# Eight-head attention with a routed layer on either side: VectorE's group work and combination late in the step, GpSimd's diagonals last

## The reference, cut to what the change touches

`B` is 32 sequences of `T` = 128 tokens with `D` = 128. The change acts in the seventh layer (attention, 8 heads of 64) with the sixth's combination ahead of it and the eighth's dispatch behind it.

## Time and profile before

| | |
|---|---|
| measured time, median of 3 | 1832.01 us (1831.49 to 1834.94) |
| span of the profiled execution | 1828.9 us |
| PE / DVE / ACT / POOL busy in the whole span | 81% / 71% / 53% / 47% |
| PE busy from 1480 to 1520 us, 1600 to 1640 us | 40.00 of 40, 38.90 of 40 |
| DVE busy in the same stretches | 33.39, 33.23 of 40 |
| POOL busy in the same stretches | 20.42, 24.91 of 40 |
| DVE aggregation (L2245, L275) | 170 and 171 ns each |
| DVE normalization for the router (L2257) | x32, 36.6 us idle before it, released by POOL rsD |
| granted TensorE clock, 1440 to 1720 us | 1.00 |

### The profile page before, as it was taken

One profiled execution on the slowest core, in us unless ns is written; L12 is line 12 of the kernel. 1 busy time (PEld: TensorE's weight loads), 2 busy tenths in 40 slices (PEclk: granted clock), 3 DMA queues, 4 the chain that ended last, 5 costly groups with the idle time before them and its releaser, 6 DMA issues. The chain is left out here.

```text
span 1828.9 us, 37607 instructions
## 1 busy us (share of the span) xinstructions
PE 1480.1 (81%) x11614; PEld 1149.2 (63%) x11614; DVE 1300.8 (71%) x4152; ACT 975.6 (53%) x2017; POOL 855.7 (47%) x1432
## 2 busy tenths in 40 slices
PE   5999948966998998888885888888666999999830
PEld 3666638955777777555553555555466898888630
DVE  4999952267877776688875888888555688887522
ACT  2888835556343333577772877788433444444310
POOL 2456653375100000233325777898545555665426
PEclk9999978989899999699995999999878899999975
DMA  6777126611000000000000000000075000000043
GB/s 209 239 259 249 42 68 207 184 49 37 1 2 1 1 1 1 7 9 9 9 3 1 1 2 1 6 9 7 23 208 174 14 14 14 20 21 18 25 141 89
DMA packets 60977, 108.56 MB, mean 59 GB/s; under 512 B 11716, under 2 KB 49749, under 8 KB 59989
## 3 DMA queue, kind: packets, MB, share of 16 engines
q1 hardware_dynamic: 54644, 93.67, 16.3%
q0 software_dynamic: 6144, 12.60, 2.3%
HBM read 89.72 MB, written 52.17 MB: 78 GB/s over the span
## 5 line engine op out<-in xcount | busy, mean ns | idle before, releaser
L717 DVE TENSOR_REDUCE parts<-PS 128x8 fp32r<-128x1024 f32 x192 | 234.2, 1220 | 42.8 <-PE PS L463 38.7
L955 ACT ACTIVATE P<-PS 128x1024 f32<-128x1024 f32 x192 | 198.3, 1033 | 67.3 <-PE PS L478 67.2
L932 ACT CAST qS<-PS 32x512 fp32r<-32x512 f32 x384 | 220.9, 575 | 8.3 <-PE PS L430 4.9
L1799 DVE SCALAR_TENSOR_TENSOR X<-PS,wt,X 128x128 f32 (+1 forms) x480 | 134.5, 344 | 46.2 <-PE PS L1642 39.9
L1931 ACT ACTIVATE P<-PS,w_f_b 128x512 f32<-128x512 f32 x128 | 88.0, 687 | 143.1 <-PE PS L1623 141.3
L279 POOL TENSOR_TENSOR ve<-mv,eps_t 128x1 f32<-128x1 f32 x160 | 31.7, 198 | 265.2 <-DVE mv L275 262.5
L1642 PEld LDWEIGHTS PS<-w_f_w,P 128*128 128x128 f32 x1024 | 129.6, 192 | 39.9 <-issue 28.0
L1642 PE MATMUL PS<-w_f_w,P 128*128 128x128 f32 x1024 | 141.5, 282 | 13.8 <-DVE X L1799 12.0
L430 PE MATMUL PS<-ident_r,parts 128*128 128x128 f32 x768 | 126.7, 293 | 30.2 <-issue 25.8
L478 PE MATMUL PS<-qS,kS 128*128 128x512 f32 x384 | 147.2, 438 | 1.0 <-ACT P L955 0.8
L430 PEld LDWEIGHTS PS<-ident_r,parts 128*128 128x128 f32 x768 | 105.8, 201 | 54.4 <-issue 43.2
(11 more groups left out here) (303 smaller groups left out, 4283.7 us busy)
## 6 DMA issues: line engine op xcount, KB each, us to landing
P<-in_f_blob SPq DMA_DIRECT2D x12, 578.0 KB
Y<-in_f_blob SPq DMA_DIRECT2D x11, 578.0 KB
ctxT<-in_ctxT SPq DMA_DIRECT2D x128, 48.0 KB
tok<-hs SPq DMA_DIRECT2D x46, 128.0 KB, 3.1
hs<-yo SPq DMA_DIRECT2D x46, 128.0 KB, 4.0
P<-in_f_blob SPq DMA_DIRECT2D x12, 450.0 KB
Y<-in_f_blob SPq DMA_DIRECT2D x11, 450.0 KB
w_f_w<-in_f_w SPq DMA_DIRECT2D x2, 1024.0 KB, 5.6
```

The lines of the kernel that those rows point to most:

```text
L717: e.tensor_reduce(parts[:, it.s, 0, 8 * half:8 * half + 8, 3, 0], S_ps[:, :, :].rearrange("p i (j t) -> p (i j) t", t=T), AXX, ALU.max)\
L932: m = e.copy(qS[r, it.s % 2, :, j, :], TP[0][r, :].rearrange("p (g t) -> p g t", g=4))
L955: e.activation(P[:, it.s % 2, 8 * half:8 * half + 8, :].rearrange("p h t -> p (h t)"), ST_ps[:, :, :].rearrange("p j n -> p (j n)"), ACT.E ...
L1799: m = e.scalar_tensor_tensor(out=X_s, in0=rows, scalar=wt[:, b, s, x:x + 1], in1=X_s, op0=ALU.mult, op1=ALU.add)
```

```diff
@@ attention8, vector @@
                 for item in unrolled(last):
-                    if pre and (it := item(0)):
-                        pre["combine"](e, it)
                     if it := item(0 + lead):
-                        if pre and isinstance(it.n, int) and it.n == B - 1:
-                            e.wait_ge(pre["s_comb"], pre["combined"](B))
+                        if pre:
+                            e.wait_ge(pre["s_comb"], pre["combined"](it.n + 1))
                         stats(e, it, pre is not None)
-                    if post:
-                        if it := item(O + post["STATS"]):
-                            e.wait_ge(s_done, at(s_done, it.n + 1))
-                        post["v_rows"](e, item, O)
+                    if post and (it := item(O + post["STATS"])):
+                        e.wait_ge(s_done, at(s_done, it.n + 1))
+                        post["v_stats"](e, it)
                     if it := item(5 + lead):
                         v_residual(it)
                     if post:
                         post["v_route"](e, item, O)
+                        if it := item(O + post["STATS"]):
+                            post["v_aggregate"](e, it)
                     if it := item(2 + lead):
                         v_low(it)
                     if it := item(1 + lead):
                         norm(e, it, h[:, it.s, :])
+                    if post and (it := item(O + post["NORM"])):
+                        post["v_norm"](e, it)
+                    if pre and (it := item(0)):
+                        pre["combine"](e, it)
+                    if it := item(0 + lead):
+                        aggregate(e, it)
                     if it := item(4 + lead):
                         v_heads(it, 0)
                     if it := item(2 + lead):
                         v_max(it)
                     if it := item(4 + lead):
                         v_heads(it, 1)
-                    if it := item(0 + lead):
-                        aggregate(e, it)
+                    if post:
+                        post["v_groups"](e, item, O)
@@ attention8, pool @@
                 for item in unrolled(last if post else 2):
+                    if post:
+                        if it := item(O - lead + post["STATS"]):
+                            post["g_rsqrt"](e, it)
+                        post["g_scatters"](e, item, O - lead, 1)
                     if pre and (it := item(0)) and it.n + 2 < B:
                         pre["gather"](e, it.n + 2)
                     if it := item(1):
                         g_bias(it)
+                    if it := item(0):
+                        rsqrt(e, it)
                     if it := item(2):
                         g_diagonals(it)
-                    if it := item(0):
-                        rsqrt(e, it)
-                    if post:
-                        post["g_route"](e, item, O - lead)
@@ routed @@
                 if not rms and (it := item(O + STATS)):
                     v_aggregate(e, it)
+                v_groups(e, item, O)
+
+            def v_groups(e, item, O):
                 if last_of(item(O + SELECT)):
                     v_largest(e, item(O + SELECT).g)
...
+            def g_scatters(e, item, O, lag):
                 for s in range(RING):
-                    it = item(O + PLACE + 1 + s)
+                    it = item(O + PLACE + 1 + s + lag)
                     if last_of(it) and it.g < GROUPS - 1:
                         g_scatter(e, Item(it.g, s))
```

More of the change, by code:

```diff
@@ L2455, in g_route @@
                     g_rsqrt(e, it)
+                g_scatters(e, item, O, 0)
+            def g_scatters(e, item, O, lag):
                 for s in range(RING):
-                    it = item(O + PLACE + 1 + s)
+                    it = item(O + PLACE + 1 + s + lag)
                     if last_of(it) and it.g < GROUPS - 1:
@@ L2602, in routed @@
                         pe_read_by_a=pe_read_by_a, pe_read_by_v=pe_read_by_v, pe_turn=pe_turn, pe_logits=pe_logits,
-                        pe_positions=pe_positions, v_start=v_start, v_rows=v_rows, v_route=v_route,
+                        pe_positions=pe_positions, v_start=v_start, v_rows=v_rows, v_groups=v_groups, v_stats=v_stats, v_aggregate=v_aggregate,
+                        v_norm=v_norm, NORM=NORM, g_rsqrt=g_rsqrt, g_scatters=g_scatters, v_route=v_route,
                         g_route=g_route, a_route=a_route, a_squares=a_squares, ahead=lambda e: None, sync=sync, tensor=tensor, vector=vector, gpsimd=pool, scalar=scalar,
```

## The result

The kernel got slower: 1840.62 us (median of 20 runs, 1835.14 to 1843.74) against 1833.72 us (20 runs, 1828.21 to 1839.17), a ratio of 1.0038 with a 95% interval of 1.0029 to 1.0047. That is 7 us. The profiled execution has a span of 1836.2 us against 1828.9 us.

A forecast was written before the change was run, and what follows sets the result against it. TensorE was taken to bound the stage; 9 to 16 us from full steps, 1 to 2 from the first six and 0 to 2 from group work, start and tail within 1, gave 1845 us, between 1834 and 1855.

The forecast's parts named there:

- 0.75: VectorE, projection to first half of heads: normalization, combination and two aggregations add 1.0 us, about 0.75 us with overlap.
- the tail: Behind the last residual: start and tail were said to stay within 1 us.
- what bounds the step: Steady step: TensorE bounds it; VectorE's additions, less 0.1 to 0.2 us slack, make it 9.05 + 0.6 = 9.65 us.
- The first six intervals: The six steps before the router starts: said to give 1 to 2 us.
- The hold-up: VectorE's combination, where GpSimd delays it: up to 0.3 us more a step.
- group work beside GpSimd's diagonals: Groups whose VectorE work now runs beside GpSimd's diagonals: another 0 to 2 us.
- TensorE bounds the stage: The 32 residuals' stage: TensorE sets the time, VectorE costs only about 0.24 us a step, chiefly with group work.
- the savings ahead of the residual: VectorE before the residual: shortening the 1.53 us combination and removing the 1.13 us reciprocal root wait frees mostly slack.
- the 9.29 us a step: Old step between residuals, held against 9.65 us: 0.36 to 0.65 us over some 24 full steps, 9 to 16 us.
- A perfect order: VectorE's cost of about 0.24 us a step, chiefly with group work: removing it would give back some 7 us.

The follow-up runs named there:

- late groups alone: The kernel before the change, with only VectorE's group part (choice, places, weights) moved to the end of its step: 1829.43 us against 1835.12, ratio 0.9971.
- GpSimd's list as before: The kernel after the change, with GpSimd's whole list in its old order and the scatters without the lag: 1845.46 us, ratio 1.006 against the kernel before.

## Why the forecast of a slower kernel was right, and its size too large

The prediction was 1845 us, 1834 to 1855 us, with a chance of 0.78 of slower; measured were 1840.62 us, 7 us above before.

**The main cause of the outcome** is that the change put the router's normalization, the combination and two aggregations into the one stretch of VectorE's step that TensorE waits for, from the residual, which takes up the output projection, to the first half of the heads. In the median of the full steps (intervals 3 to 26 between the 32 residuals) this stretch grew from 2.86 to 3.50 us, 0.64 us where 0.75 was forecast, and the steps without place work (`v_place`, once in four steps) grew from 9.13 to 9.65 us in the mean. With the normalization and the combination moved behind the heads, and nothing else, the kernel took 1831.05 us instead of 1840.62. With the normalization done twice in that stretch it took 1849.05 us, with it done twice behind the heads 1841.86 us. What the two aggregations cost no run shows by itself.

In the two profiled executions the account is: 26 steps without place work cost 11.1 us more, five with it 7.3 us less, and the tail from the last residual to the last scatter 3.5 us more. That makes 7.3 us, the difference of the spans (the 0.4 us more ahead of the first residual and the 0.4 us less behind the last scatter cancel).

**Right: what bounds the step.** The step was said to go from 9.05 to 9.65 us, up to 0.3 us more where GpSimd holds up the combination. Full steps took 9.45 to 9.75 us, with singles up to 10.1. The first six intervals together grew by 2.2 us, a little over the 1 to 2 that was said. The hold-up was there: 0.55 us instead of 0.29 in 8 of 32 combinations. The 0 to 2 us more that group work beside GpSimd's diagonals was to cost didn't come: steps with place work took 9.58 us, no more than the others.

That TensorE bounds the stage was only half true. The profile page shows it busy 40.00 of 40 us between 1480 and 1520 us before the change, yet what was added to VectorE's stretch came out in the time: 0.64 us more in it made a step without place work 0.52 us longer. After the change the second normalization there took 0.26 us from start to start and made full steps 0.24 us longer (9.64 to 9.88). Before the change the two engines were nearly level. The Trainium skill says in "Perfetto Trace Analysis", section "Identifying the Most-Contended Engine", that matmul busy time is no good measure of how near TensorE is to its limit, because its instructions are pipelined; by that rule the full 40.00 doesn't show that TensorE alone set the step, and the trace agrees, since VectorE's 0.64 us more cost 0.52 us.

**Right: the savings ahead of the residual were mostly slack.** The combination's 1.53 us became 0.29 and the 1.13 us wait for the reciprocal root went; in return VectorE waits 68.7 us instead of 8.5 for the projection.

**Wrong: the old step that the new one was held against.** The failing term is the 9.29 us a step, the mean over all 31 intervals. That mean takes in short ones, 8.8 to 9.0 us in the first four and 8.9 down to 7.3 us in the last four. It was held against 9.65 us for a full step, over some 24 steps beside the first six, which was to give 9 to 16 us. Behind the first six, the full steps (intervals 7 to 26) took 9.54 us before and 9.66 us after: the new step was met, and the difference was 0.13 us a step, not 0.36, in sum 2.6 us. The five intervals behind them (27 to 31) were counted as full steps too, but they got 1.0 us shorter. So these 25 intervals cost 1.6 us instead of 9 to 16.

**Wrong with it: the gain in the steps with place work was taken too small.** A perfect order was to give back some 7 us in all, by the same mean. Each of the five steps with place work stood 1.9 us above its neighbours, 9.4 us in all, and gave back 1.5 us, from 11.04 to 9.58: 7.3 us. With the late groups alone the kernel before took 1829.43 instead of 1835.12 us. With the groups put back ahead of the residual in the changed kernel it still took 1840.42 us, so there either of the two moves, late groups or the emptied front, is enough.

**Wrong: the tail.** It was to stay within 1 us and grew by 3.5 us. At the last residual 13 scatters of 1.26 us were left instead of 11. One is the lag of a GpSimd iteration: with the groups ahead of the residual and without the lag 12 were left and the tail was 1.3 us shorter. The other fits the router's aggregation, which now stands behind the residual, so that GpSimd waits 5.03 us for it and holds back the scatter behind it in its list. With the aggregation ahead of the residual 11 were left and the tail was 1.1 us shorter again, but in an execution whose clock fell ahead of the last residual, so this share isn't clean. With the groups alone put back ahead of the residual the tail was 0.7 us shorter. These are 3.1 of the 3.5 us, from one profiled execution each, and the shares needn't add up in another order: with late groups alone on the kernel before, again at the lower clock, the tail was 18.42 us with 12 scatters left, as long as after the whole change (18.45).

The errors ran against each other: the steps were to cost some 13 us and cost 3.8, the tail was to cost 1 us at most and cost 3.5. Each alone would have stayed inside the range of 1834 to 1855 us; that the forecast was only 4 us off is in part luck.

## What to carry to other kernels

Compare a step with its own kind: list the intervals of one recurring instruction, and take the mean phase by phase, since fill and drain steps in a mean over all hide what full steps cost. Before an instruction is moved, ask where in the step its engine waits and for what: work put ahead of the wait was nearly free here, and work put behind it was paid almost in full (a second normalization cost the kernel 1.2 us ahead of the wait, though it took 1.57 us instead of 0.34 there, and 8.4 us behind it). And follow each engine's order into the drain, where a place further down the list means one more item of a serial queue left at the end.

## What the hardware showed

Some of VectorE's elementwise instructions on SBUF ended only when GpSimd's did. Before the change the combination started at 1608.50 and ended at 1610.03 us, while GpSimd's diagonals ran from 1607.99 to 1609.89; alone it takes 0.26 to 0.29 us. The group work at the end of the step now meets them too (timeline, after):

```profile
1613.30 1.89 POOL L1460 TENSOR_TENSOR parts<-ident,mx 128x1024 fp32r<-128x1024 f32 x1
1613.37 0.42 DVE L1405 TENSOR_TENSOR vx<-PS,rec 128x256 f32<-128x256 f32 x1
1613.71 0.17 DVE L2310 TENSOR_REDUCE rmax<-tmp 128x4 f32<-128x32 f32 x1
...
1613.92 1.32 DVE L2311 TENSOR_TENSOR selc<-tmp,rmax 128x32 bf16<-128x32 f32 x1
```

The same `selc` instruction took 0.19 us at 1726.91 us, where GpSimd was idle. Inside the diagonals' time, the instruction that reads one operand from PSUM (0.42 us) and the reduction of one SBUF operand (0.17 us) ran at their usual length; only the one with two SBUF operands was held, to 1615.24, when the diagonals had ended at 1615.19. A normalization, one SBUF tensor and two scalars by pointer, was held in the same way where it was put behind the heads, 1.90 us instead of 0.34. The Trainium skill says in "SBUF — State Buffer", section "SBUF: two separate sides", that the two engines share a port pair as an exclusive lock, held for the whole instruction, and names VectorE instructions with two SBUF inputs (against a GpSimd instruction that reads SBUF) or in a two-port mode as those that need it. The trace agrees: each of these three held instructions ended within 0.2 us of the diagonals' end. In which mode the normalization ran no row shows.

The granted clock fell within the drain, at a place that differed between the profiled executions, which were of different kernels. It was 1.00, the 2.4 GHz level, up to the last residual in both traces of the comparison, and fell to 0.50, the 1.2 GHz level, behind it. In three of the experiments (GpSimd's list as before, late groups alone, the router's aggregation first) it fell 6 to 10 us ahead of the last residual, with TensorE busy 2.4 to 2.7 of 4 us in the window before, and made the last interval 9.65 to 10.64 us instead of 7.3 to 7.5. A tail read from one execution is compared only where the clock was the same.
